# Layer 1 of a two-layer attention kernel: probabilities as the stationary operand, V with a column of ones as the moving one

## The diff under test

In layer 1, PV makes the transposed probabilities the stationary operand and moves V, 9 columns for each head, of which the ninth is one; so a query lies on a partition and the sum of its probabilities comes out beside the output. One task NO divides the output of all heads at once, OT transposes it, VectorE copies it, and one matmul (op) projects it. The chain R and the accumulation of sums on ScalarE go away in layer 1, `wo1` and `vcols` lose their padding, layer 1 uses three score banks, warm matmuls write a free quarter of the PV bank, and the order lists are rearranged, with T44, T51, T54 and T55 copied by VectorE and other places for the warm tasks.

```
+V_COLS = 9
 ORDER pe, from the start of layer 1 (before, after):
-        down01 k51 ln30 q41 q40 ln31 k40 k42 k43 SP40 vbias01 k50 k41 SP41 T40 T41 vbias00 T42 v41 SP42 v40 R40 T43 PV40 T44
-        R41 SP43 T45 PV41 R42 T46 PV42 T47 o40 R43 PV43 o41 o42 o43 warm00 v50 warm00 ln40 warm00 warm00 q50 warm00 q51 SP50
-        warm00 warm00 warm00 warm00 T50 SP51 warm00 warm00 T51 T52 R50 SP52 T53 R51 PV50 T54 SP53 T55 PV51 R52 T56 PV52 T57
-        o50 R53 o51 PV53 o52 o53 warm00 warm00 warm00 warm00 ln50 warm00 warm00 up10 up11 down10
+        warm00 warm00 gate01 up01 down01 k51 ln30 warm00 warm00 warm00 warm00 q41 warm00 q40 warm00 ln31 k40 warm00 warm00 k42
+        warm00 warm00 warm00 warm00 warm00 warm00 k43 SP40 warm00 warm00 warm00 warm00 warm00 k41 SP41 warm00 v41 T40 T41 SP42
+        T42 k50 warm00 v40 T43 SP43 PV40 T44 T45 PV41 T46 warm00 T47 PV42 PV43 vbias00 OT40 warm00 op40 warm00 warm00 warm00
+        warm00 warm00 ln40 warm00 q50 warm00 q51 warm00 warm00 vbias01 SP50 warm00 warm00 v50 warm00 SP51 T50 warm00 T51
+        warm00 SP52 T52 PV50 T53 SP53 T54 PV51 T55 T56 PV52 T57 warm00 warm00 PV53 OT50 warm00 op50 warm00 warm00 warm00
+        warm00 warm00 ln50 warm00 warm00 warm00 up10 up11 warm00 down10
...
 def score_bank_of(g):
-    return g % SCORE_BANKS if g < 4 * BLOCKS else g % 2
+    return g % SCORE_BANKS
...
 PV, layer 1, TensorE:
-                            for kb in range(TT):
-                                for j in range(4):
-                                    last = mm(pv_bank[SLOT * j:SLOT * (j + 1), 0:P], V1[cross][:, kb, 4 * i + j, :],
-                                              probsT[:, (g + j // 2) % 4, kb, (j % 2) * P:(j % 2 + 1) * P],
-                                              start=(kb == 0), stop=(kb == TT - 1), tile_position=(0, SLOT * j))
+                        for g in (BLOCKS * u + 2 * i, BLOCKS * u + 2 * i + 1):
+                            pe.wait_ge(t_copied(g), nth(t_copied(g), *block_task("T", g)))
+                            for j, h in enumerate(heads_of(u, g % BLOCKS)):
+                                for kb in range(TT):
+                                    last = mm(pv_bank[:, h * V_COLS:(h + 1) * V_COLS], probsT[:, g % 4, kb, j * P:(j + 1) * P], V1[cross][:, kb, h, :],
+                                              start=(kb == 0), stop=(kb == TT - 1))
...
-                    elif kind == "R":
...
+                    elif kind == "OT":
+                        nc.tensor.transpose(b[:, 0:P], o_q[:, :, :].rearrange("p a b -> p (a b)"), ident[:, :]).then_inc(side_ready, 1)
+                    elif kind == "op":
+                        mm(b[:, 0:D], o_t[:, :], wo1_s[:, UNITS[u][1], :], start=True, stop=True).then_inc(o_part, 1)
...
 S, ScalarE:
-                            last = fn(probs[:, g % 4, j, :], score_bank[score_bank_of(g)][:, j * S:(j + 1) * S], ACT.Exp,
-                                      bias=neg_max[:, g % 4, j:j + 1], accum_out=den[:, g % 4, j:j + 1])
+                            if u < 4:
+                                last = fn(probs[:, g % 4, j, :], scores, ACT.Exp, bias=neg_max[:, g % 4, j:j + 1], accum_out=den[:, g % 4, j:j + 1])
+                            else:
+                                last = fn(probs[:, g % 4, j, :], scores, ACT.Exp, bias=neg_max[:, g % 4, j:j + 1])
...
 NO and OT, VectorE:
+                        dve.wait_ge(pv_done, nth(pv_done, "PV", u, 3))
+                        out_of_pv = pv_bank[:, 0:HEADS * V_COLS].rearrange("p (h d) -> p h d", h=HEADS)
+                        nc.vector.reciprocal(rd1[:, :], out_of_pv[:, :, 8]).then_inc(rd1_ready, 1)
+                        tt_op(o_q[:, :, :], out_of_pv[:, :, 0:8], rd1[:, :].unsqueeze(2).to_broadcast([P, HEADS, 8]), ALU.mult).then_inc(o_normed, 1)
...
+                        nc.vector.tensor_copy(o_t[:, :], b[:, 0:P]).then_inc(o_t_ready, 1)
```

More of the change, by code:

```diff
@@ L79 @@
         PV00 v03 k10 T03 S05 S06 T04 PV01 k12 S07 T05 S10 k11 T06 PV02 k13 S11 T07 S12 PV03 T10 S13 S14 T11 S15 T12 v10 T13
[L80 to L83, removed]
+        PV10 S16 v13 q20 S17 T14 PV11 T15 S20 q21 T16 T17 S21 PV12 S22 S23 PV13 T20 S24 v11 T21 S25 S26 T22 q30 q31 T23 PV20
+        T24 S27 S30 T26 T25 PV21 S31 S32 PV22 T30 T27 S33 S34 T31 PV23 S35 T32 T33 S36 PV30 S37 T34 T35 PV31 T36 T37 PV32
+        gate00 PV33 gate01 k51 q40 k40 k42 q41 k43 S40 S41 k41 S42 T40 v41 T41 S43 S44 v40 T42 S45 T43 S46 S47 T45 k50 T46 T47
+        q50 q51 S50 S51 S52 T50 v50 S53 S54 T52 T53 S55 S56 S57 T56 T57 up10 up11
     """,
@@ L88 @@
         N14 z10 N15 S16 ln10 S17 q20 N16 N17 S20 N20 S21 S22 S23 N21 q21 N22 N23 S24 S25 add10 stat11 N24 z11 ln11 S26 N25 S27
[L89 to L92, removed]
+        N26 q30 S30 N27 S31 q31 S32 N30 S33 N31 N32 S34 scale10 N33 N34 S35 S36 add20 S37 N35 stat20 N36 N37 z20 ln20 add30
+        stat21 up00 z21 ln21 down00 stat30 up01 z30 down01 stat31 ln30 z31 k51 ln31 q40 k40 k42 q41 S40 S41 k43 S42 k41 S43
+        S44 S45 S46 S47 T44 k50 NO40 vbias00 OT40 add40 stat40 z40 ln40 q50 q51 S50 S51 S52 S53 T51 S54 vbias01 S55 S56 T54
+        S57 T55 NO50 OT50 add50 stat50 z50 ln50 down10
     """,
@@ L95 @@
         stat00 stat01 z00 z01 wsplit02 wsplit10 wsplit03 wsplit11 stat10 stat11 z10 stat20 z11 z20 stat21 z21 stat30 stat31
-        R40 z31 R41 z30 R42 R43 stat40 R50 z40 R51 R52 R53 stat50 z50
+        z31 z30 stat40 z40 stat50 z50
     """,
@@ L152, in signals_of @@
     if kind == "PV":
-        return [("pv_done", "pe", 1), ("o_copied", "act", 1) if u < 4 else ("o_scaled", "dve", 1)]
+        return [("pv_done", "pe", 1)] + ([("o_copied", "act", 1)] if u < 4 else [])
     if kind == "up":
@@ L158, in signals_of @@
         "v": [("side_ready", "pe", 1), ("v_ready", "act", 1)],
-        "R": [("rd_ready", "dve", 1), ("rd_spread", "pool", 1), ("side_ready", "pe", 1), ("r_ready", "act", 1)],
+        "NO": [("rd1_ready", "dve", 1), ("o_normed", "dve", 1)],
+        "OT": [("side_ready", "pe", 1), ("o_t_ready", "dve", 1)],
+        "op": [("o_part", "pe", 1)],
         "o": [("o_part", "pe", 1)],
@@ L174, in slots_of @@
     return (2 * half, 2 * half + 1), S if (kind, u) == ("k", 5) else P
-SIDE = ("ln", "ctx", "q", "k", "v", "vbias", "gate", "up", "down", "R", "o")
+SIDE = ("ln", "ctx", "q", "k", "v", "vbias", "gate", "up", "down", "OT", "o", "op")
 def is_side(task):
@@ L187, in release_of @@
     kind, u, _ = task
-    if kind == "o":
+    if kind in ("o", "op"):
         return "x_ready"
@@ L193, in release_of @@
         return "act0_ready" if u == 0 else "act1_ready"
-    return {"ln": "h32_ready", "ctx": "c_hi_ready", "v": "v_ready", "vbias": "bias_ready", "gate": "gelu", "down": "x_ready", "R": "r_ready"}[kind]
+    return {"ln": "h32_ready", "ctx": "c_hi_ready", "v": "v_ready", "vbias": "bias_ready", "gate": "gelu", "down": "x_ready", "OT": "o_t_ready"}[kind]
 class Counts:
@@ L222, in __init__ @@
                 turn, held = 1 - held, None
-        same = [task for task in order["pe"] if task[0] == "PV"]
+        same = [task for task in order["pe"] if task[0] == "PV" and task[1] < 4]
         for n, task in enumerate(same):
@@ L240, in block_task @@
     u, b = divmod(g, BLOCKS)
[L241 to L247, removed]
+    return (kind, u, b // 2 if kind == "PV" else b)
 def heads_of(u, b):
@@ L279, in build @@
         wv1 = [sb("wv1_sa_s", [P, P]), sb("wv1_ca_s", [DC, P])]
-        wo1_s = sb("wo1_s", [P, 2, 4, D])
+        wo1_s = sb("wo1_s", [P, 2, D])
         w1_1s = sb("w1_1s", [P, DF])
@@ L284, in build @@
         rows = sb("rows", [P, 6, D])
-        vcols = sb("vcols", [P, 2, 4, P])
+        vcols = sb("vcols", [P, 2, P])
         ident = sb("ident", [P, P])
@@ L310, in build @@
         qk1_lows = sb("qk1_lows", [P, 2, 512])
-        V1 = [sb(f"v1_{c}", [P, TT, HEADS, SLOT]) for c in range(2)]
+        V1 = [sb(f"v1_{c}", [P, TT, HEADS, V_COLS]) for c in range(2)]
         o_un = sb("o_un", [P, 8, P])
-        wk_ca_f = V1[1][0:DC, :, :, :].rearrange("p a b c -> p (a b c)")
         probs = sb("probs", [P, 4, 2, S])
@@ L322, in build @@
         den, rd = sb("den", [P, 4, 2]), sb("rd", [P, 4, 2])
-        rd_wide, r_rows = sb("rd_wide", [P, 2, 4, SLOT]), sb("r_rows", [P, 2, P])
+        rd1, o_q, o_t = sb("rd1", [P, HEADS]), sb("o_q", [P, HEADS, 8]), sb("o_t", [P, P])
         gate = sb("gate", [P, TT, 4, P])
+        wk_ca_f = gate[0:DC, :, :, :].rearrange("p a b c -> p (a b c)")
         hidden = sb("hidden", [P, TT, 4, P])
@@ L354, in build @@
         o_copied, x_ready, bias_ready = sem("o_copied"), sem("x_ready"), sem("bias_ready")
-        rd_spread, r_ready, o_scaled = sem("rd_spread"), sem("r_ready"), sem("o_scaled")
+        rd1_ready, o_normed, o_t_ready = sem("rd1_ready"), sem("o_normed"), sem("o_t_ready")
         gelu, act0_ready, act1_ready = sem("gelu"), sem("act0_ready"), sem("act1_ready")
@@ L362, in build @@
             qk1_low, qk1_ready, v_ready, max_done, probs_ready, rd_ready, normed_pool, normed_dve, t_copied_act, t_copied_dve,
```

(127 more changed lines are left out.)

10 lines of the change are left out of this document (2 added, 8 removed).

## The program it belongs to

```
def _mha(q_in, kv_in, wq, bq, wk, bk, wv, bv, wo, bo):
    q = (q_in @ wq.T + bq)   # 16 heads of 8
    k = (kv_in @ wk.T + bk)
    v = (kv_in @ wv.T + bv)
    scores = einsum('bhqd,bhkd->bhqk', q, k) * 8 ** -0.5
    p = softmax(scores)
    o = einsum('bhqk,bhkd->bhqd', p, v)      # 128 wide over all heads
    return o @ wo.T + bo
x = x + _mha(ln(x), ln(x), ...)
x = x + _mha(ln(x), context, ...)
```

## The kernel as it stood

| | |
|---|---|
| time, median of 3 runs (lowest to highest) | 159.49 us (158.78 to 159.69) |
| time of the profiled execution | 158.45 us |
| its span, slowest core (all cores) | 156.3 us (152.5 to 156.3) |
| busy: PE, PEld, DVE, ACT, POOL | 136.3, 109.6, 96.7, 109.3, 20.0 us |
| mean granted TensorE clock of cores 0 to 7 | 0.945, 0.998, 1.000, 0.998, 1.000, 0.989, 0.997, 0.965 |
| core 0, 131 to 146 us: PE busy, granted clock | 14.85 of 15 us, 0.54 |
| core 1, 131 to 146 us: PE busy, granted clock | 11.43 of 15 us, 1.00 |

### Profiler output for the unedited kernel

The page is one execution under the profiler, slowest core; times in us unless marked ns, Lnnn a source line. Parts: engine busy times, 40 slices in busy tenths (PEclk is TensorE's granted clock), DMA queues, the critical chain, the costliest instruction groups (busy, mean ns, idle before and its releaser), DMA issues. The chain is left out here.

```text
span 156.3 us, 3533 instructions; the slowest of 8 cores (152.5 to 156.3 us)
## 1 busy us (share of the span) xinstructions
PE 136.3 (87%) x1204; PEld 109.6 (70%) x1204; DVE 96.7 (62%) x278; ACT 109.3 (70%) x333; POOL 20.0 (13%) x40
## 2 busy tenths in 40 slices
PE   7199789999999999999999997869888667999863
PEld 6167376789887798798889887647765555766752
DVE  0275639989899569986789426776753334344230
ACT  3137654899987979689989671788998146787602
POOL 3130393000001000200000312100021100200020
PEclk9999987999999999999999999999999997555999
DMA  4899999910000000000000000000000000000000
GB/s 89 190 295 282 287 303 362 332 42 6 0 0 4 0 0 4 0 2 4 0 4 0 2 0 4 0 0 2 0 4 0 0 4 0 0 0 2 4 2 17
DMA packets 4001, 8.79 MB, mean 56 GB/s; under 512 B 816, under 2 KB 1552, under 8 KB 3856
## 3 DMA queue, kind: packets, MB, share of 16 engines
q1 hardware_dynamic: 3584, 7.88, 16.9%
q0 software_dynamic: 112, 0.39, 1.1%
q10 hardware_dynamic: 288, 0.29, 0.9%
HBM read 8.50 MB, written 0.07 MB: 55 GB/s over the span
## 5 line engine op out<-in xcount | busy, mean ns | idle before, releaser
L819 ACT ACTIVATE probs<-bank,neg_max 128x256 f32<-128x256 f32 x96 | 45.0, 486 | 8.1 <-DVE neg_max L917 6.6
L917 DVE TENSOR_REDUCE neg_max<-bank 128x2 f32<-128x512 f32 x48 | 31.8, 683 | 10.2 <-PE bank L655 7.7
L673 PE MATMUL bank<-ident,probs 128*128 128x128 f32 x192 | 31.5, 299 | 1.4 <-ACT probs L819 1.3
L831 ACT ACTIVATE probsT<-bank 128x512 f32<-128x512 f32 x47 | 28.4, 615 | 3.5 <-PE bank L673 3.4
L673 PEld LDWEIGHTS bank<-ident,probs 128*128 128x128 f32 x192 | 23.6, 153 | 6.7 <-ACT probs L819 3.0
L925 DVE TENSOR_SCALAR probs<-probs,rd 128x256 f32<-128x256 f32 x64 | 21.5, 378 | 1.1
L819 ACT ACTIVATION_READ_ACCUMULATOR probs<-bank,neg_max 128x1 f32 x96 | 20.8, 217 | 0.0
L701 PE MATMUL bank<-probsT,v 128*64 128x128 f32 x256 | 17.5, 279 | 0.0
L466 POOL TENSOR_TENSOR rstd<-ve,half_neg 128x1 f32<-128x1 f32 x10 | 5.7, 576 | 82.3 <-DVE ve L879 82.3
L701 PEld LDWEIGHTS bank<-probsT,v 128*64 128x64 f32 x256 | 13.6, 136 | 2.4 <-issue 1.2
L725 PE MATMUL bank<-wo_s,o_un 128*128 128x128 f32 x80 | 12.7, 289 | 0.0
(11 more groups left out here) (105 smaller groups left out, 221.4 us busy)
## 6 DMA issues: line engine op xcount, KB each, us to landing
wo_s<-in_wo SPq DMA_DIRECT2D x1, 1024.0 KB, 15.4
probsT<-in_wqk_sa SPq DMA_DIRECT2D x3, 256.0 KB, 8.3
wv_sa_s<-in_wv_sa SPq DMA_DIRECT2D x1, 512.0 KB, 9.7
wq_ca_s<-in_wq_ca SPq DMA_DIRECT2D x1, 512.0 KB, 12.6
wo_s<-in_wo SPq DMA_DIRECT2D x1, 512.0 KB, 15.0
vcols<-in_vcols SPq DMA_DIRECT2D x1, 512.0 KB, 16.4
w_0s<-in_w SPq DMA_DIRECT2D x1, 512.0 KB, 16.4
wqk_sa_s<-in_wqk_sa SPq DMA_DIRECT2D x1, 512.0 KB, 17.0
```

Source lines behind the costliest of these rows:

```text
L673: last = nc.tensor.transpose(t_bank[g % 2][:, kb * 256 + j * P:kb * 256 + (j + 1) * P], probs[:, g % 4, j, kb * P:(kb + 1) * P], ident[:, :])
L819: last = fn(probs[:, g % 4, j, :], score_bank[score_bank_of(g)][:, j * S:(j + 1) * S], ACT.Exp, bias=neg_max[:, g % 4, j:j + 1], accum_out ...
L831: fn(probsT[:, g % 4, :, :].rearrange("p a b -> p (a b)"), t_bank[g % 2][:, :], ACT.Copy).then_inc(t_copied_act, 1)
L917: nc.vector.tensor_reduce(neg_max[:, g % 4, :], scores, AX.X, ALU.max, negate=True).then_inc(max_done, 1)
```

## A guess before measuring

Layer 1's rounds, bound by ScalarE's score loop at 3.35 us, would become TensorE-bound at 2.4 to 3.1. Saving 3.5 us less 1.6 for serial unit ends nets 1.9, from 159.5 to 157.6 us, range 154.5 to 161.5.

## Measured

New time over old: 1.0995, so slower.

The changed kernel takes 176.11 us (median of 5 runs, 174.28 to 187.06) against 159.62 us for the kernel before on the same chip. The ratio is 1.0995, with a 95% interval of 1.0932 to 1.1058: the change makes the kernel 10% slower. The ratio leaves out two runs of the changed kernel, 177.64 and 187.06 us; in the second one whole die had a lower clock. The forecast was 157.6 us, 154.5 to 161.5.

The account below looks back on a forecast made before the run.

Parts of the forecast that it names:

- The clock as a tail risk: Layer 1: a core at half clock meets a TensorE-bound loop, giving about 162 us; slower in any way had chance 0.29.
- The price of PV: Layer 1 PV task: sixteen loads of 128 columns instead of 32, estimated at 1.7 us against 0.64, or 1.0.
- TensorE then becomes the new bound, 2 to 7 us are saved: Layer 1's eight rounds: TensorE work of 2.4 to 3.1 us replaces 3.35 us each; 3.5 us taken as saved.
- The score loop: Cross unit of layer 1: scores and exponentials for two blocks, 3.35 us a round, could fall to about 2.5 us.
- the prediction's own sum: TensorE work in a layer 1 round: 0.5 us scores, 0.9 transposes, 1.0 to 1.7 PV, together 2.4 to 3.1.
- The serial end costs 0.8 us more in each unit: End of both layer 1 attention units: division, transpose, copy and projection in sequence, 0.8 us more each, 1.6 together.

## Looking back

### Why the prediction was wrong

**The main cause of the 10%.** In layer 1 the new PV task is sixteen loads of 128 weight columns with 9 columns streamed after each, and in these trains the granted clock of TensorE fell to 0.5 (1.2 GHz) on every core, in both attention units (on core 3 only at the end of the self unit's last one). A task takes 1.85 us at full clock and 3.42 at half, and as TensorE had become the bound of layer 1, the doubling went straight into the time. With the same loads, the same waits and the same order but 144 columns streamed instead of 9, the mean clock of a core was 0.979 to 1.000 in the profiled execution, with no dip in layer 1, and the kernel took 161.5 us instead of 176: about 14 of the 16 us are the clock's, at the least, since the wider stream costs a little itself. With 36 columns every PV task ran at full clock too, and the kernel took 162.0 us. The clock did not fall because TensorE idled: in the changed kernel it was busy 14.00 of 14 us at a clock of 0.50. In the kernel before, whose PV tasks stream 128 columns, cutting them to 9 lowered the mean clock as well (0.982 to 0.955). The time stayed (ratio 1.0007), since the kernel before already has cores at a low clock and the slowest core sets the time; a cross unit at half clock took 24.8 us there instead of 22.7, where the changed kernel's took 31.3 instead of 23.4. On one core, from the last feed-forward matmuls of layer 0 to the last residual add, the kernel before takes 152.03 - 98.46 = 53.6 us, with 144 columns 157.16 - 99.67 = 57.5, and the change as made 168.51 - 98.89 = 69.6.

The Trainium skill's page "TensorE: Matmul & The Clock Gate" (section "HAM oscillation — how this bites in real kernels") gives the rule as TensorE not idling for long. This trace does not agree as far as its busy records tell: the clock fell in a stretch with 14.00 of 14 us busy. What exactly the gate counts no run here separates: more columns also mean more products and more writes to PSUM.

**The clock as a tail risk (failed step).** The prediction named it, as the strongest way to slower, priced at 162 us for one core at half clock in one unit as in the profile before. The mechanism was right, its reach and its price wrong: it met every core, in both units, and it cost about 8 us in a cross unit, where 162 us is 4.4 above the forecast. The step that failed was to take the clock of the kernel before as given, when the change itself set it, by replacing matmuls of 128 columns with matmuls of 9. The profile before gave a sign that the clock can fall here, a core at 0.54 through its cross unit; nothing in it tied that to the columns streamed, and only the runs showed it.

**The price of PV.** The prediction took 1.0 to 1.7 us for a PV task, from 0.109 us for a load of 128 columns, and in the sum leaned to the middle. At full clock it is 1.85 us with 9 columns, 1.87 with 36 and 2.13 with 144: the loads set it, and streaming a few columns instead of many saved little. The Trainium skill's page "TensorE: Matmul & The Clock Gate" (section "LDWEIGHTS (loading the stationary operand)") has a load time in ns of the columns loaded divided by 1.2, which makes 107 ns for 128; sixteen make 1.71 us, an estimate by that page, and the trace has 1.85.

**"TensorE then becomes the new bound, 2 to 7 us are saved" (mis-sized).** The bound was right, the saving not. The table follows core 2 of five runs; its clock was full in layer 1 in all but the second.

| core 2, us | before | 9 columns, as made | 36 columns | 144 columns | 144, half of the loads |
|---|---|---|---|---|---|
| self unit, first scores to the end of the last PV task | 16.76 | 22.49 | 16.97 | 17.85 | 13.92 |
| cross unit, the same | 16.22 | 23.11 | 15.75 | 16.68 | 13.02 |
| last PV task's end to the residual add, each unit | 1.0 | 2.6 | 2.1 | 2.1 | 2.1 |
| layer 1, from the last add of layer 0 to its own last add | 52.3 | 68.3 | 54.4 | 56.2 | 48.6 |

The score loop did fall, from 3.34 us for two blocks to 2.23, below the 2.5 that the prediction gave it (ScalarE's relief, the third score bank and the new order together; no run separates them). But with 36 columns at full clock both units together saved 0.3 us, where the prediction took 3.5, and with 144 columns they lost 1.6. By the prediction's own sum a round of two blocks now has 0.5 us of scores, 1.04 of transposes (0.9 in the prediction) and 1.87 of PV, no less than the 3.35 before. It also counted the saving in all eight rounds, though a round took 3.35 us only while scores were being made: the last two PV tasks of the cross unit began 1.99 and 2.48 us after the one ahead, in the kernel before, and 2.6 us after it with 36 columns. With 144 columns and half of the loads left out the kernel took 154.4 us, 7.1 less than with all of them, and 2.7% less than the kernel before: the loads of 128 columns ate what the shorter loop gave.

**"The serial end costs 0.8 us more in each unit".** About right: at full clock, with 144 columns, it took 151.46 - 149.35 = 2.1 us from the last PV's end to the add, against 146.18 - 145.18 = 1.0 before, so 1.1 us; at half clock 2.6. A cost that the sum put at nothing: layer 1 began later with the new order, at 100.2 us in the mean of all cores of the four profiled runs that have it, against 99.4 in the two with the old one. Why stays open.

So even without the fall of the clock there was nothing to gain. With 144 columns the kernel is 0.7 to 2.1% slower than before, at 161.5 us. The wider stream is at most 8 x (2.13 - 1.85) = 2.2 us of that, so an estimate for 9 columns at full clock is 159.3 to 161.5 us, against 159.2 for the kernel before, measured beside it; with 36 columns, whose PV task is 0.02 us longer than that with 9, the kernel took 162.0. The kernel before's time has a low clock on its slowest cores in it: core against core at full clock, layer 1 takes 54.4 us with 36 columns and 52.3 before.

### What to carry to other kernels

When the stationary and the moving operand change places, count what TensorE then does for each loaded weight: if the moving side is only a few columns wide, the task costs its weight loads, however little is streamed. Look then at the granted clock as part of the change's price, above all where TensorE becomes the bound: a busy record of 100% does not protect it. To see in one run how much of a loss is the clock's, stream more columns with the same loads and compare.

### What the runs showed of the hardware

The granted clock fell to 0.50 while TensorE's records had no gap for 14 us, and it stayed at 1.00 in an equally gapless stretch (10.00 of 10 us) in which each load was followed by 144 columns instead of 9. Sixteen times the columns made the kernel 14 us faster. Loading 128 weight columns and streaming 9, 36 or 144 behind them gave a mean clock of 0.889, 0.979 and 0.996 over the whole kernel; with 36 the PV work itself ran at 1.00 on all eight cores of the profiled execution. A load with its matmul took 0.116, 0.117 and 0.133 us at full clock (a task's 1.85, 1.87 and 2.13 us by 16), and 0.214 us with 9 columns at half clock.
